# Keys projected ahead of queries, and chunk 0's stack transfers issued by two engines

## The edit

- Each chunk's key projection comes ahead of its queries (and, in chunk 0, ahead of the folding of the query weights) in the planner's stream, and so on the engines.
- Chunk 0's twelve query-stack transfers are issued half by SyncE (heads 0 and 1) and half by ScalarE (heads 2 and 3), and the plan has a job for each half.
- The planner's durations of three inputs change: x of chunk 0 5500 ns (9500), the query weights 5000 (4000), folding the query weights 3400 (1000). The plan of the whole latent stage is made anew with them.
- On TensorE the wait for a free PSUM slot is written ahead of the wait for the data. `keep_warm` is added, but its table `warm` is never filled, so it writes no instructions.

```diff
-    for name, ns in (("x0", 9500), ("wq", 4000), ("kv", 500), ...
+    for name, ns in (("x0", 5500), ("wq", 5000), ("kv", 500), ...
...
             p.job(f"project{c}_ACT", "ACT", ("from", "turn_x", c, k), 600, [("turn_x", c, k)] + ...
                   frees=("turn_x", c, k))
+        p.job(f"project{c}_PE", "PE", ("key", c), 1720, [("from", "turn_x", c, DC - 1)], holds=True)
+        p.job(f"project{c}_ACT", "ACT", ("high_k", c), 600, [("key", c)] + earlier("stack_keys", c - 2))
+        p.job(f"project{c}_DVE", "DVE", ("from", "key", c), 710, [("high_k", c)], frees=("key", c))
         if c == 0:
             absorb(0)
         for m in range(DC):
             p.job(f"project{c}_PE", "PE", ("query", c, m), 1720, ...
...
-        p.job(f"project{c}_PE", "PE", ("key", c), 1720, [("from", "turn_x", c, DC - 1)], holds=True)
-        p.job(f"project{c}_ACT", "ACT", ("high_k", c), 600, [("key", c)] + earlier("stack_keys", c - 2))
-        p.job(f"project{c}_DVE", "DVE", ("from", "key", c), 710, [("high_k", c)], frees=("key", c))
...
-        p.job(f"project{c}_PE", "PE", ("absorb", n), 1000, ...
+        p.job(f"project{c}_PE", "PE", ("absorb", n), (3400, 1000)[n], ...
...
-        p.job("stack", "SP", ("stack", c), 7200, [("from", "query", c, DC - 1)] + ..., lands=3400)
+        if c == 0:
+            p.job("stack_half", "ACT", ("stack_half", c), 3600, [("from", "query", c, DC - 1)], lands=3400)
+        p.job("stack", "SP", ("stack", c), 7200 if c else 3600, [("from", "query", c, DC - 1)] + ..., lands=3400)
...
-            p.job("piece", "PE", piece, max(120, w * 0.44), [("stack", c)] + ...
+            p.job("piece", "PE", piece, max(120, w * 0.44), [("stack", c), ("stack_half", 0)] + ...
...
-                            for h in range(GH):
+                            for h in range(GH // 2 if c == 0 else GH):
                                 sp.dma_start(att.words(stacks.q[to, first:first + att.groups, h * CH:(h + 1) * CH]),
                                              att.words(q_part[qp][32 * h:32 * h + 32, c % att.buffers])).then_inc(stacked[c], 16)
...
+                def stack_half(c):
+                    for m in range(DC):
+                        wait_freed(act, ("query", c, m))
+                    for j, (qp, _) in enumerate(att.pairs):
+                        to = slice(32 * j, 32 * j + 32)
+                        for h in range(GH // 2, GH):
+                            act.dma_start(att.words(stacks.q[to, 0:att.groups, h * CH:(h + 1) * CH]),
+                                          att.words(q_part[qp][32 * h:32 * h + 32, c % att.buffers])).then_inc(stacked[c], 16)
```

More of the change, by code:

```diff
@@ L51 @@
 WEIGHTS_AFTER = 2
+WARM = 0.62
 def wait(eng, sem, value):
@@ L137, in __init__ @@
         self.table, self.lands = {}, {}
+        self.open_at, self.warm = {}, {}
     def job(self, stream, engine, key, ns, follows=(), holds=False, frees=None, port=False, lands=0):
@@ L224, in run @@
             if holds:
-                self.slot[key], self.prior[key] = where, self.filled[where]
+                prior = self.filled[where]
+                self.open_at[key] = self.done[self.freed_by[prior]] + 230 if prior else 0.0
+                self.slot[key], self.prior[key] = where, prior
                 self.filled[where] = key
@@ L230, in run, with keep_warm @@
         return max(self.done.values())
+    def keep_warm(self, share, start=0.0, window=3400, column=230):
+        busy, free = [], start
+        for key in self.order:
+            if self.jobs[key][0] != "PE":
+                continue
+            begins, ends = self.starts[key], self.starts[key] + self.jobs[key][1]
+            if key in self.open_at:
+                at = max(free, self.open_at[key])
+                used = sum(max(0.0, min(e, begins) - max(b, begins - window)) for b, e in busy[-60:])
+                count = int(0.85 * (begins - at - 100) / column)
+                if used < share * window and begins - free > 300:
+                    count = min(max(count, 1), int(window * 3 / column))
+                    self.warm[key] = count
+                    busy.append((begins - count * column, begins))
+            busy.append((begins, ends))
+            free = ends
 def plan_latent(att):
@@ L245, in earlier @@
         return [(kind, n, *more)] if n >= 0 else []
-    for name, ns in (("x0", 9500), ("wq", 4000), ("kv", 500), ("x1", 2000), ("masks", 1500), ("wo", 4500), ("x2", 2000), ("x3", 2000)):
+    for name, ns in (("x0", 5500), ("wq", 5000), ("kv", 500), ("x1", 2000), ("masks", 1500), ("wo", 4500), ("x2", 2000), ("x3", 2000)):
         p.job("in", "IN", ("in", name), ns)
@@ L279, in absorb @@
         c = 0
-        p.job(f"project{c}_PE", "PE", ("absorb", n), 1000, [("in", ("wq", "wo")[n])], holds=True)
+        p.job(f"project{c}_PE", "PE", ("absorb", n), (3400, 1000)[n], [("in", ("wq", "wo")[n])], holds=True)
         p.job(f"project{c}_ACT", "ACT", ("from", "absorb", n), 600, [("absorb", n)], frees=("absorb", n))
@@ L290, in plan_latent @@
         before = (j - att.buffers + 1) * att.groups - 1
-        p.job("stack", "SP", ("stack", c), 7200, [("from", "query", c, DC - 1)] + ([("scores", *steps[last_step[before]], last_row)] if before >= 0 else []), lands=3400)
+        if c == 0:
+            p.job("stack_half", "ACT", ("stack_half", c), 3600, [("from", "query", c, DC - 1)], lands=3400)
+        p.job("stack", "SP", ("stack", c), 7200 if c else 3600, [("from", "query", c, DC - 1)] + ([("scores", *steps[last_step[before]], last_row)] if before >= 0 else []), lands=3400)
         if j == WEIGHTS_AFTER:
@@ L311, in plan_latent @@
             w, masked = piece[4], piece[5]
-            p.job("piece", "PE", piece, max(120, w * 0.44), [("stack", c)] + [("stack_keys", k) for k in range(c + 1)], holds=True)
+            p.job("piece", "PE", piece, max(120, w * 0.44), [("stack", c), ("stack_half", 0)] + [("stack_keys", k) for k in range(c + 1)], holds=True)
             p.job("read", "DVE", ("from", *piece), 90 + 1.25 * w if masked else 75 + 1.02 * w, [piece] + ([("masks",)] if masked else []), frees=piece)
@@ L362, in plan_latent @@
     urgency = {name: 0 for name in p.streams}
-    urgency.update({"stack": 0, "round": 4, "turn_w_PE": 7, "turn_w_ACT": 7, "turn_w_DVE": 7, "scale_w": 1,
+    urgency.update({"stack": 0, "stack_half": 0, "round": 4, "turn_w_PE": 7, "turn_w_ACT": 7, "turn_w_DVE": 7, "scale_w": 1,
                     "piece": 3, "read": 2, "sums": 3.9, "values": 4, "scores": 5, "exp": 2, "add": 0.5})
@@ L370, in plan_latent @@
     p.finish = p.run(urgency, ("values", "sums"))
+    for n, bank in enumerate(banks):
+        p.open_at[("scores", *bank)] = p.done[("exp", *banks[n - SCORE_BANKS])] + 230 if n >= SCORE_BANKS else 0.0
+    pass
     return p
@@ L883, in free_slot, with keep_warm @@
                         wait_freed(pe, schedule.prior[op])
+                    keep_warm(op, slot(op))
                     return slot(op)
+                def keep_warm(op, out):
+                    for _ in range(schedule.warm.get(op, 0)):
+                        nc.tensor.matmul(out[:].rearrange("p (h n) -> p h n", h=GH), kept["ident16"][:],
+                                         kept["ident16"][:].unsqueeze(1).to_broadcast([P, GH, P]), start=True, stop=True)
                 def absorb(op):
@@ L905, in turn_x @@
                     _, c, k = op
+                    out = free_slot(op)
                     pe.wait_ge(have_xn, c + 1)
-                    out = free_slot(op)
                     for t in range(tiles):
@@ L948, in piece @@
                         pe.wait_ge(keys_stacked[k], 16 * n_key_stacks)
-                    nc.tensor.matmul(free_slot(op)[:, 0:w], stacks.q[0:MROW, u % att.ring, row * P:(row + 1) * P],
+                    nc.tensor.matmul(out[:, 0:w], stacks.q[0:MROW, u % att.ring, row * P:(row + 1) * P],
                                      stacks.k[0:MROW, g % att.kv_groups, c * CH:c * CH + w], start=True, stop=True).then_inc(slot_filled, 1)
@@ L954, in turn @@
                     u = op[1]
+                    out = free_slot(op)
                     pe.wait_ge(row_max_ready, u + 1)
-                    nc.tensor.matmul(free_slot(op)[0:rows, 0:P], row_max[u % 2][:], ident[:], start=True, stop=True).then_inc(slot_filled, 1)
+                    nc.tensor.matmul(out[0:rows, 0:P], row_max[u % 2][:], ident[:], start=True, stop=True).then_inc(slot_filled, 1)
                 def turn_gu(op):
                     c, first = divmod(op[1], -(-GU_TILES // GH))
+                    out = free_slot(op)
                     pe.wait_ge(rounded, GU_PARTS)
-                    out = free_slot(op)
                     for i, t in enumerate(range(first * GH, min(GU_TILES, (first + 1) * GH))):
@@ L983, in scores @@
                     number = bank_number[op[1:]]
+                    out = ps_s[number % SCORE_BANKS]
+                    wait(pe, probs_ready, number - SCORE_BANKS + 1)
+                    keep_warm(op, out)
```

(14 more changed lines are left out.)

## The computation

```python
q = (x @ wq).reshape(Bq, Tq, N_KV, N_REP, HEAD_DIM)          # 8 heads in 2 groups
k_lat = (x @ wk_down).reshape(Bq, Tq, N_KV, D_LAT)            # D_LAT = 32
v_lat = (x @ wv_down).reshape(Bq, Tq, N_KV, D_LAT)
k = jnp.einsum('bkhl,ld->bkhd', k_lat, wk_up)
v = jnp.einsum('bkhl,ld->bkhd', v_lat, wv_up)
scores = jnp.einsum('bqhrd,bkhd->bhrqk', q, k) * scale        # causal mask, softmax
y = jnp.einsum('bhrqk,bkhd->bqhrd', probs, v)
x = x + y.reshape(Bq, Tq, N_HEADS * HEAD_DIM) @ wo
x = x + ffn(layernorm(x))
x = x + rotary_attention(layernorm(x))
x = x + ffn(layernorm(x))
```

## The kernel as it stood

| what | value |
|---|---|
| time, median of 3 runs (lowest to highest) | 814.09 us (812.97 to 815.25) |
| the profiled execution's own time | 814.98 us |
| its span on the slowest core, core 1 | 813.2 us |
| PE (TensorE) busy | 726.0 us, 89% |
| DVE (VectorE) busy | 567.2 us, 70% |
| ACT (ScalarE) busy | 367.1 us, 45% |
| POOL (GpSimd) busy | 280.4 us, 34% |

### One profiled run, no edit

How to read it: one execution, slowest core, us unless ns; L and a number is a source line. 1 busy time by engine, 2 the same in 40 slices (tenths; PEclk the granted TensorE clock), 3 DMA queues, 4 the chain that set the end, 5 groups by cost and what they waited for, 6 DMA issues and landing times.

```text
span 813.2 us, 12917 instructions; the slowest of 8 cores (805.9 to 813.2 us)
## 1 busy us (share of the span) xinstructions
PE 726.0 (89%) x3938; PEld 415.7 (51%) x3938; DVE 567.2 (70%) x1416; ACT 367.1 (45%) x763; POOL 280.4 (34%) x307
## 2 busy tenths in 40 slices
PE   4998987998999999999888898999788999999864
PEld 4445544554545445443666677777442233344543
DVE  2327577889899999600599999997639999824523
ACT  2432405541555556675133444454432057687611
POOL 4221005661676886767422334233310000002010
PEclk9996877995899999999999999999758599999966
DMA  8440071012000000000120000000100000000000
GB/s 233 101 113 21 7 178 31 2 38 69 1 2 2 15 2 16 2 15 1 43 35 1 1 2 1 0 1 2 26 1 15 0 1 2 9 9 21 14 14 6
DMA packets 22300, 21.47 MB, mean 26 GB/s; under 512 B 8634, under 2 KB 16828, under 8 KB 22204
## 3 DMA queue, kind: packets, MB, share of 16 engines
q1 hardware_dynamic: 21468, 19.07, 9.3%
q0 software_dynamic: 768, 1.57, 0.8%
HBM read 11.29 MB, written 0.62 MB: 15 GB/s over the span
## 4 chain that ended last, share of the span: by engine, by line
PE 25%; DVE 12%; issue 8%; ACT 4%; POOL 2%; DMA 0%; POOLq 0%; SPq 0%; ACTq 0%; DVEq 0%
PE rotary_ps_slot L1589 5%; PE rotary_ps_slot L1668 4%; PE rotary_ps_out L1629 4%; PE rotary_ps_slot L1685 3%; PE rotary_ps_scores L1611 3%; ACT rotary_probs L1719 3%; DVE rotary_h_work L2029 2%; DVE rotary_piece_max L1952 1%; DVE rotary_h_source L2050 1%; PE rotary_ps_slot L1555 1%; PE rotary_ps_slot L1543 1%; PE rotary_ps_slot L1648 1%; PE rotary_ps_slot L1644 1%; DVE rotary_tile_shift L2005 1%; PE rotary_ps_slot L1677 1%
## 5 line engine op out<-in xcount | busy, mean ns | idle before, releaser
L1131 ACT ACTIVATE latent_probs<-latent_ps_scores 128x512 f32<-128x512 f32 (+1 forms) x320 | 148.8, 547 | 156.7 <-PE latent_ps_scores L991 95.3
L1203 POOL TENSOR_TENSOR latent_both<-latent_probs 128x512 f32<-128x512 f32 (+2 forms) x144 | 156.9, 1113 | 84.3 <-ACT latent_probs L1131 83.6
L949 PE MATMUL latent_ps_slot<-latent_k_stack,latent_q_stack 96*128 96x512 f32 (+3 forms) x320 | 130.7, 462 | 11.4 <-DVE latent_piece_max L1267 7.8
L1263 DVE TENSOR_REDUCE latent_piece_max<-latent_ps_slot 128x1 f32<-128x512 f32 x192 | 119.1, 680 | 11.2 <-PE latent_ps_slot L949 10.7
L991 PE MATMUL latent_ps_scores<-latent_q_stack,latent_k_stack 98*128 98x512 f32 (+1 forms) x320 | 118.5, 417 | 2.2 <-ACT latent_probs L1131 2.0
L1719 ACT ACTIVATE rotary_probs<-rotary_ps_scores 128x512 f32<-128x512 f32 (+3 forms) x160 | 72.4, 553 | 68.5 <-PE rotary_ps_scores L1611 53.2
L949 PEld LDWEIGHTS latent_ps_slot<-latent_k_stack,latent_q_stack 96*128 96x128 f32 x320 | 65.1, 214 | 64.7 <-issue 58.5
L991 PEld LDWEIGHTS latent_ps_scores<-latent_q_stack,latent_k_stack 98*128 98x128 f32 x320 | 64.3, 203 | 25.3 <-ACT latent_probs L1131 12.0
L1589 PE MATMUL rotary_ps_slot<-rotary_k_stack,rotary_q_stack 96*128 96x512 bf16 x160 | 66.7, 462 | 6.4 <-DVE rotary_piece_max L1952 3.2
L1267 DVE CUSTOM_DVE_ANT_0 latent_ps_slot<-latent_ps_slot,future_q 128x128 f32<-128x128 f32 (+3 forms) x128 | 60.3, 511 | 15.1 <-PE latent_ps_slot L949 14.3
L1015 PE MATMUL latent_ps_out<-latent_probs,latent_v_tiles 128*32 128x512 f32 (+3 forms) x640 | 69.4, 552 | 0.4 <-ACT latent_probs L1131 0.4
(11 more groups left out here) (190 smaller groups left out, 1136.4 us busy)
## 6 DMA issues: line engine op xcount, KB each, us to landing
latent_q_stack<-w_gate_up_T_high SPq DMA_DIRECT2D x32, 128.0 KB, 2.5
x_tok<-in_x SPq DMA_DIRECT2D x4, 512.0 KB, 9.4
latent_q_stack<-w_gate_up_T_low SPq DMA_DIRECT2D x16, 128.0 KB, 2.6
latent_inverse_all<-latent_inverse SPq DMA_DIRECT2D x28, 64.0 KB, 1.9
latent_k_stack<-latent_k_part POOLq DMA_DIRECT2D x24, 64.0 KB, 2.4
raw_gu<-in_w_gu SPq DMA_DIRECT2D x1, 1408.0 KB, 10.3
latent_probs<-in_wqT_a SPq DMA_DIRECT2D x1, 1024.0 KB, 8.9
latent_probs<-in_wo_a SPq DMA_DIRECT2D x1, 1024.0 KB, 9.3
```

Source lines behind the costliest of these rows:

```text
L949: nc.tensor.matmul(free_slot(op)[:, 0:w], stacks.q[0:MROW, u % att.ring, row * P:(row + 1) * P], stacks.k[0:MROW, g % att.kv_groups, c * C ...
L1131: nc.scalar.activation(probs[:, s % att.probs_slots, bank, off:], ps_s[number % SCORE_BANKS][:, off:], ACT.Exp, scale=att.scale).then_inc( ...
L1203: nc.gpsimd.tensor_tensor(both[:, a % SUM_BUFFERS, bank, off:], probs[:, 2 * pair % att.probs_slots, bank, off:], probs[:, (2 * pair + 1) ...
L1263: nc.vector.reduce_max(piece_max[:, u, row, c:c + 1], scored, AX_X).then_inc(slot_read, 1)
```

## Measured

Change in run time: +0.89%.

The change takes 821.87 us (median of 4 runs) against 814.13 us: a ratio of 1.0089, 95% interval 1.0065 to 1.0112. It is slower by 0.9%. In some runs two or more cores were granted a lower clock, about 0.87 and less against 0.88 to 0.92: one of the four runs of the change is such a run (834.38 us), and all times and median spans from here on are taken from the runs, or the single cores, at 0.88 or more, which leaves the change three runs with a median of 821.35 us.

What follows compares the result with a forecast made beforehand. Up to the first score TensorE, working strictly in planned order, was taken as the bound. About 3.5 us of 5.2 us lost ahead of that score were counted as gain, giving 810.5 us, range 804.5 to 816.5.

Steps and rivals of the forecast that it cites:

- SyncE's list, halved, gives the stack back 1 to 4 us sooner: Chunk 0's stack transfers: halving SyncE's list gives back six issues, about 4 us; on balance the stack comes 1 to 4 us earlier.
- the way to the other side (817 us): Slow keys (about 3.4 us) and ScalarE's issues delaying chunk 1's transposed x slide projections about 3 us; slower by over 0.3%: 0.23.
- The queries end 2 to 3 us later, unless the keys bring TensorE to speed: Chunk 0: 1.93 us of key work moves ahead of folding; faster query products could return up to 2.7 us.
- The plan can put more products into the gaps: With input times nearer the measured ones, more of unit 0's products fit between the later projections, ahead of the first score.
- The stretch ahead of the first score, of which 3.5 us were to come back: TensorE from 60 to 74 us: 2.26 us idle plus 2.9 us from slow clock; of 5.2 us about 3.5 counted.
- A gain there should last to the end: After the first score TensorE is nearly always busy, so a gain ahead of it should last to the end.

## Looking back

### Why the prediction was wrong

The prediction was 810.5 us, 3.6 us faster; the kernel became 7.7 us slower. The main cause is the half of the transfers given to ScalarE. Issuing six takes ScalarE 4.2 us, just when TensorE needs its copies. With SyncE issuing all twelve again, and the order of work on every engine left as the change has it, TensorE's wait for ScalarE's copy of the values fell from 2.05 to 2.70 us to 0.47 us on all eight cores, and the kernel took 814.93 us (ten runs) instead of 821.35 (three runs); the median core took 807.3 us instead of 810.9. What the moved keys and the moved transposes cost beside it is not told apart.

- **SyncE's list, halved, gives the stack back 1 to 4 us sooner, and that pays ahead of the first score.** This is the step that failed first: transfers were issued sooner that were not the last thing waited for. In the kernel before, the last transfer of chunk 0's stack landed at 40.61 us on core 1, by its semaphore in the trace, and the first product on it ran at 42.39 us, right behind the transposes of chunk 2, with no idle time of TensorE ahead of it; on the eight cores the stack lay ready 1.0 to 2.0 us before that product. The gain in landing was also smaller than the gain in issuing. With ScalarE's half as the only part of the change in TensorE's planned work, issuing all twelve took 4.7 us instead of 8.7 us on core 5, but from the first issue to the last landing it was 10.3 us instead of 12.2 us, and the first product came 9.7 us after that landing. In the change itself the issues began at 34.16 us instead of 28.43 us, since the queries were late. The Trainium skill (DMA: Bandwidth & Descriptors, section "Issuing engines are not separate DMA queues") says that transfers of all issuing engines run on the same 16 DMA engines, and that issuing from several saves only the time the sequencer needs to start them. The trace agrees: on that core 4.0 us were saved in issuing and 1.9 us in landing, and ScalarE paid 4.2 us for it.
- **ScalarE's six issues: nothing in the sum, 3 us together with slow keys as the way to the other side (817 us).** The mechanism of that rival, a copy that ScalarE makes late because of its issues, is the one that was measured, and the size was short. In the changed kernel it was first the copy of the values that waited for the issues, and TensorE waited for it, 2.48 us on core 3. With ScalarE's half as the only part of the change in TensorE's planned work, the first score came 4.9 us later than before, but there ScalarE's order had also changed, by a normalization of 2.07 us ahead of a copy, so that 4.9 us is not the price of the issues alone.
- **The queries end 2 to 3 us later, unless the keys bring TensorE to speed.** The delay was there, and the relief came on some cores only. The keys took 3.67 us ahead of the folding against 1.93 us behind the queries. In the changed kernel the folding then took 4.10 and 4.29 us on two cores and 7.04 us on six (before: 6.87 us); the two cores had their first scores at 77.4 and 79.1 us, the six at 80.4 to 82.4 us. Over the four profiled kernels with the keys ahead it was fast on 11 of 32 cores. With the keys ahead and both ScalarE's issues and the moved transposes taken back, the queries ended at 30.67 us on core 5, where in the kernel before they ended at 25.89 us on the same core: 4.8 us later. The first score came 2.7 us later in the mean, of which up to 2.0 us belong to ScalarE's changed order there.
- **The plan can put more products into the gaps.** It did not. With the keys first the planner put chunk 1's transposes ahead of chunk 0's queries, where they hold two of the three PSUM slots; TensorE waited twice for 1.41 us. The same move, made alone in the kernel before, brought the first score 8.4 us later and the time to 821.93 us. What it costs within the change is not known. The stretch ahead of the first score, of which 3.5 us were to come back, has about the same idle time and clock as before, 7 us later.
- **A gain there should last to the end.** The delay did last: 7.5 us at the first score, 6.6 us at the last latent score, as means of the cores.
- **Not weighed: the order of TensorE's waits.** It made the kernel faster. With only this order changed, the median core took 804.9 us against 809.3 us. So it hid part of the loss: measured from the kernel with that order alone, the whole change costs 6.0 us in the median core (810.9 against 804.9 us) and 10.4 us in the time (821.35 against 810.9 us, the latter from two runs). The slowest core of the change got nearly nothing back behind the latent stage (424.6 us), so the time shows nearly the full delay.

### What to carry to other kernels

Before a transfer is issued sooner or by two engines, look for the instruction that waited for its landing; if there is none, the issues cost the engine that makes them, and here each cost ScalarE 0.6 to 0.9 us in the middle of its copies. Where a planner writes the order, a change of one duration or place can let work of a later step run ahead and hold the few slots; compare the orders of all engines before the times. That holds for a part taken back, too: the edit that held the transposes back also moved a normalization of ScalarE ahead of a copy, and TensorE waited 2.0 us more for it. When the end is set by the slowest of eight cores, look at all cores: the median core lost 2.9 us where the time lost more than 7 us, and the first scores of one kernel lay up to 6.9 us apart.

### What the runs showed of the hardware

- The order of two waits ahead of the same matmul, with the same work and slots, changed when TensorE's granted clock came back from 0.50 to 1.00 in the rotary stage: 15 us windows at the same distance from the first rotary score had 0.77 before and 1.00 after on core 5 (0.77 and 0.85 on core 0), and the stage took 154.2 us and 152.4 us in the mean.
- The same eight query products took 3.67 us behind busy TensorE work and 6.60 us after a stretch in which it was busy for 5.87 of 10 us and the granted clock was 0.81.
- The same folding took 6.87 to 7.04 us on most cores and 4.0 to 4.3 us on 11 of the 32 cores of the four kernels with the keys ahead. The trace's first entry of the granted clock, at 1.00, lies at 16.1 to 18.1 us on these 11 cores and at 28.0 to 30.1 us on the 21 others, behind the folding; with the keys behind the queries it lies at 22.8 to 28.2 us. Ahead of the first entry the profile shows 1.00 (so for 12 to 30 us on core 3) while the keys take 3.67 us against 1.93 us later, so the 1.00 there is not to be read as a granted clock.
